# Attention's stacking transfers issued by SyncE instead of ScalarE, and the sums over states placed ahead of the replication of dt on TensorE

### Which function is being tuned?

```python
# attention over a row or a column: 8 heads of 16, with a relative bias
q, k, v = conv1x1(x, qkv_w, qkv_b)             # per line of 224 tokens
y = softmax(q @ k.T * 16**-0.5 + bias) @ v
...
# Mamba, 256 inner channels, 16 states
dt = softplus(dt_r @ W_dt + b_dt)
def step(h, inp):
    dt_t, B_t, C_t, x_t = inp
    dA = exp(dt_t[:, :, None] * A)
    h = dA * h + (dt_t * x_t)[:, :, None] * B_t[:, None, :]
    y = einsum('bds,bs->bd', h, C_t)           # the sum over states
    return h, y
y = (y + D * xc) * silu(z)
return y @ W_out
```

### What does the change do?

The thirteen small DMAs per pair move from ScalarE's stream to SyncE's, whose loop now runs pair by pair: stacking for pair m + 2, a slice of a block's load, a slice of a block's store, then the lift for pair m + 1. A block's load and its store are each cut into seven DMAs, one per pair. In the Mamba stages `sum_states` stands ahead of `replicate` in TensorE's order, in every fourth slot; the sums, the replications and their waits are otherwise as they were.

```diff
--- before.py
+++ after.py
@@ -824,15 +824,15 @@
                     if not last:
                         for step in due(steps, u):
                             step(c + 1, 1 - p)
-                    for v in replicas(u):
-                        m, unit = chunk_of(c, v)
-                        if v < UNITS or not last:
-                            replicate(m, p if v < UNITS else 1 - p, unit)
                     if u % 4 == 2:
                         if u >= 10:
                             sum_states(c, p, (u - 10) // 4)
                         elif not first:
                             sum_states(c - 1, 1 - p, (u + UNITS - 10) // 4)
+                    for v in replicas(u):
+                        m, unit = chunk_of(c, v)
+                        if v < UNITS or not last:
+                            replicate(m, p if v < UNITS else 1 - p, unit)
                     if u == plan["out"] and not first:
                         project_out(c - 1, 1 - p)
 
@@ -846,7 +846,7 @@
 
 ATTN_SLOTS = dict(
     line1=0, queries=3, keys=7, values=9, line0=9, maxima=10,
-    stack=0, queries_out=6, first=8, values_out=9, finish=10, second=12, lift=12,
+    queries_out=6, first=8, values_out=9, finish=10, second=12,
     keys_out=7, split=8, norm1=8, rests=8, spread=9, third=11, norm0=15, scores=9)
 
 
@@ -883,6 +883,7 @@
     Q_PARTS, K_PARTS = (0, 0, 1, 1, 2, 0), (0, 1, 0, 1, 0, 2)
     NUM, DEN = 0, 1
     STACKS = 4
+    SLICES, LATE = 7, 3
 
     with ExitStack() as ctx:
         def sb(name, shape, dt=F32):
@@ -1015,28 +1016,62 @@
                     return dram[:, first_row:first_row + SIDE, b * BLOCK:(b + 1) * BLOCK]
                 return dram[:, first_row + b * BLOCK:first_row + (b + 1) * BLOCK, :]
 
-            def load(b):
-
-                need(eng, blk_stored[b % BUFS], 16 * (b // BUFS))
-                eng.dma_start(xb[b % BUFS][:, :, :], part(x_dram, b, 0)).then_inc(blk_loaded[b % BUFS], 16)
-
-            load(0)
-            load(1)
-
+
+            rows_in = SIDE if vertical else BLOCK
+
+            def cut(a, k):
+                n = rows_in // SLICES
+                return a[:, k * n:(k + 1) * n, :]
+
+            def load(b, k):
+                if b >= BUFS:
+                    eng.wait_ge(blk_stored[b % BUFS], 16 * SLICES * (b // BUFS))
+                eng.dma_start(cut(xb[b % BUFS], k), cut(part(x_dram, b, 0), k)).then_inc(blk_loaded[b % BUFS], 16)
+
+            def store(b, k):
+                eng.wait_ge(line_out, PB * (b + 1))
+                eng.dma_start(cut(part(out_dram, b, 1), k), cut(xb[b % BUFS], k)).then_inc(blk_stored[b % BUFS], 16)
+
+            def stack_parts(n, q):
+                eng.wait_ge(part3_ready, n + 1)
+
+                need(eng, t_filled, 16 * (n - STACKS + 1))
+                need(eng, s_filled, 16 * (n - 1))
+                for t in (0, 1):
+                    for g, part in enumerate(K_PARTS if t else Q_PARTS):
+                        eng.dma_start(st[q][HD * g:HD * g + HD, t, :, :],
+                                      parts[q % 2][:, part, t, :]).then_inc(stacked[q % 2], 16)
+
+            def lift(n, q):
+                eng.wait_ge(m_ready, n + 1)
+                need(eng, t_filled, 16 * (n - STACKS + 1))
+                eng.dma_start(st[q][KROWS:LROWS, 0, :, :], mxs[q % 2][:, :]).then_inc(lifted[q % 2], 16)
+
+            for k in range(SLICES):
+                load(0, k)
             eng.wait_ge(consts, CONSTS)
             eng.wait_ge(setup, SETUP)
-            load(2)
-            eng.dma_start(out_dram[:, 0, :], zero_row[:, :]).then_inc(edge_stored, 16)
-            eng.dma_start(out_dram[:, SIDE + 1, :], zero_row[:, :]).then_inc(edge_stored, 16)
-            for b in range(BLOCKS):
-                eng.wait_ge(line_out, PB * (b + 1))
-                eng.dma_start(part(out_dram, b, 1), xb[b % BUFS][:, :, :]).then_inc(blk_stored[b % BUFS], 16)
-                if b + BUFS < BLOCKS:
-                    load(b + BUFS)
+            for m in range(-2, PAIRS):
+                if has(m + 2):
+                    stack_parts(m + 2, (m + 2) % STACKS)
+                b, k = m // PB, m % PB
+                if m == -2:
+                    for j in range(SLICES):
+                        load(1, j)
+                    eng.dma_start(out_dram[:, 0, :], zero_row[:, :]).then_inc(edge_stored, 16)
+                    eng.dma_start(out_dram[:, SIDE + 1, :], zero_row[:, :]).then_inc(edge_stored, 16)
+                if m >= 0 and k < SLICES and b + 1 < BLOCKS and b != 1:
+                    load(2 if b == 0 else b + 1, k)
+                if b >= 1 and LATE <= k < LATE + SLICES:
+                    store(b - 1, k - LATE)
+                if has(m + 1):
+                    lift(m + 1, (m + 1) % STACKS)
+            for k in range(SLICES):
+                store(BLOCKS - 1, k)
 
             eng.wait_ge(edge_stored, 32)
             for p in range(BUFS):
-                eng.wait_ge(blk_stored[p], 16 * len(range(p, BLOCKS, BUFS)))
+                eng.wait_ge(blk_stored[p], 16 * SLICES * len(range(p, BLOCKS, BUFS)))
 
 
         @block.gpsimd
@@ -1092,11 +1127,11 @@
                             take(n + ahead, (n + ahead) % 2, buf, 2 * (r + ahead))
                         elif not last:
 
-                            need(eng, blk_loaded[(b + 1) % BUFS], 16 * ((b + 1) // BUFS) + 16)
+                            need(eng, blk_loaded[(b + 1) % BUFS], 16 * SLICES * ((b + 1) // BUFS + 1))
                             take(n + ahead, (n + ahead) % 2, nxt, 2 * (r + ahead - PB))
                     put(n, n % 2, buf, 2 * r)
 
-            eng.wait_ge(blk_loaded[0], 16)
+            eng.wait_ge(blk_loaded[0], 16 * SLICES)
             for n in range(2):
                 take_q(n, n % 2, xb[0], 2 * n)
                 take_v(n, n % 2, xb[0], 2 * n)
@@ -1122,21 +1157,6 @@
                     need(eng, pv_done, 2 * m - 1 + u // 8)
                 eng.activation(pt[:, u, :, :], psT[u % 2][0:HALF, :, :], ACT.Exp).then_inc(p_ready, 1)
 
-            def stack_parts(n, q, t):
-
-                need(eng, part3_ready, n + 1)
-
-                need(eng, t_filled, 16 * (n - STACKS + 1))
-                need(eng, s_filled, 16 * (n - 1))
-                for g, part in enumerate(K_PARTS if t else Q_PARTS):
-                    eng.dma_start(st[q][HD * g:HD * g + HD, t, :, :],
-                                  parts[q % 2][:, part, t, :]).then_inc(stacked[q % 2], 16)
-
-            def lift(n, q):
-                need(eng, m_ready, n + 1)
-                need(eng, t_filled, 16 * (n - STACKS + 1))
-                eng.dma_start(st[q][KROWS:LROWS, 0, :, :], mxs[q % 2][:, :]).then_inc(lifted[q % 2], 16)
-
             def queries(n):
                 need(eng, q_filled, n + 1)
 
@@ -1174,8 +1194,6 @@
                 for u in range(16):
                     if has(m):
                         exponential(m, u)
-                    if u in (at_slot["stack"], at_slot["stack"] + 1) and has(m + 2):
-                        stack_parts(m + 2, (q + 2) % STACKS, u - at_slot["stack"])
                     if u == at_slot["queries_out"] and has(m + 3):
                         queries(m + 3)
                     if u == at_slot["first"] and has(m + 3):
@@ -1186,8 +1204,6 @@
                         finished(m - 1, 1 - p)
                     if u == at_slot["second"] and has(m + 3):
                         second_parts(m + 3, 1 - p)
-                    if u == at_slot["lift"] and has(m + 1):
-                        lift(m + 1, (q + 1) % STACKS)
 
             run(eng, iteration)
```

### What did one profiled run look like?

One profiled execution on the slowest core, in us unless ns is written; L12 is line 12 of the kernel. 1 busy time (PEld: TensorE's weight loads), 2 busy tenths in 40 slices (PEclk: granted clock), 3 DMA queues, 4 the chain that ended last, 5 costly groups with the idle time before them and its releaser, 6 DMA issues. The chain is left out here.

```text
span 26526.1 us, 443130 instructions
## 1 busy us (share of the span) xinstructions
PE 20856.2 (79%) x104302; PEld 7926.0 (30%) x104302; DVE 22639.4 (85%) x27363; ACT 15641.8 (59%) x24791; POOL 18246.7 (69%) x15394
## 2 busy tenths in 40 slices
PE   7888788888777777777777777777777777777777
PEld 3444344443222222222222222222342222222222
DVE  6666667778999999998999999999868888888888
ACT  4444444433666666666666666666666666666666
POOL 0000111113999999998889898989748888888888
PEclk9999899999999999998999999999889899989999
DMA  5444777642111111111111111111241111111111
GB/s 83 77 78 69 79 76 78 73 84 89 34 35 35 34 35 35 35 34 35 37 37 37 37 36 37 37 37 36 77 148 31 31 31 31 31 32 31 31 31 30
DMA packets 1429763, 1301.90 MB, mean 49 GB/s; under 512 B 635313, under 2 KB 1057457, under 8 KB 1425905
## 3 DMA queue, kind: packets, MB, share of 16 engines
q1 hardware_dynamic: 1027904, 946.32, 15.1%
q10 hardware_dynamic: 393120, 313.27, 9.1%
q0 software_dynamic: 7056, 25.69, 0.2%
HBM read 303.02 MB, written 206.05 MB: 19 GB/s over the span
## 5 line engine op out<-in xcount | busy, mean ns | idle before, releaser
L442 POOL TENSOR_TENSOR chunked_hc<-chunked_hs,chunked_cc 128x512 f32<-128x512 f32 x3136 | 3930.6, 1272 | 848.4 <-PE chunked_psY L812 794.2
L442 POOL TENSOR_TENSOR backward_hc<-backward_hs,backward_cc 128x512 f32<-128x512 f32 x3136 | 3935.4, 1271 | 566.3 <-PE backward_psY L812 428.5
L442 POOL TENSOR_TENSOR forward_hc<-forward_hs,forward_cc 128x512 f32<-128x512 f32 x3136 | 3929.9, 1272 | 349.1 <-PE forward_psY L812 252.4
L664 DVE TENSOR_TENSOR_SCAN chunked_hs<-chunked_da,chunked_hs,chunked_psX 128x512 f32<-128x512 f32 x3136 | 3974.2, 1270 | 0.0
L661 DVE TENSOR_TENSOR_SCAN backward_hs<-backward_da,backward_hs,backward_psX 128x512 f32<-128x512 f32 x3136 | 3972.7, 1269 | 0.0
L664 DVE TENSOR_TENSOR_SCAN forward_hs<-forward_da,forward_hs,forward_psX 128x512 f32<-128x512 f32 x3136 | 3971.0, 1269 | 0.0
L561 ACT ACTIVATE chunked_da<-chunked_psD,chunked_decay 128x512 f32<-128x512 f32 x3136 | 2087.0, 682 | 1145.2 <-PE chunked_psD L791 995.1
L561 ACT ACTIVATE backward_da<-backward_psD,backward_decay 128x512 f32<-128x512 f32 x3136 | 2078.3, 683 | 1067.5 <-PE backward_psD L791 1061.5
L649 DVE TENSOR_TENSOR chunked_psX<-chunked_bb,chunked_psX 128x512 f32<-128x512 f32 x3136 | 2121.2, 679 | 679.1 <-PE chunked_psX L799 651.6
L561 ACT ACTIVATE forward_da<-forward_psD,forward_decay 128x512 f32<-128x512 f32 x3136 | 2076.7, 683 | 974.0 <-PE forward_psD L791 961.2
L649 DVE TENSOR_TENSOR backward_psX<-backward_bb,backward_psX 128x512 f32<-128x512 f32 x3136 | 2114.6, 677 | 441.1 <-PE backward_psX L799 428.5
(11 more groups left out here) (342 smaller groups left out, 44727.0 us busy)
## 6 DMA issues: line engine op xcount, KB each, us to landing
ah_st<-ah_parts ACTq DMA_DIRECT2D x1344, 112.0 KB, 4.7
av_st<-av_parts ACTq DMA_DIRECT2D x1344, 112.0 KB, 5.0
forward_stack<-forward_parts SPq DMA_DIRECT2D x2352, 64.0 KB, 2.0
backward_stack<-backward_parts SPq DMA_DIRECT2D x2352, 64.0 KB, 2.0
chunked_stack<-chunked_parts SPq DMA_DIRECT2D x2352, 64.0 KB, 2.0
le_hin<-h_att SPq DMA_DIRECT2D x28, 1120.0 KB, 5.8
le_vin<-v_att SPq DMA_DIRECT2D x28, 1120.0 KB, 5.7
forward_xin<-x SPq DMA_DIRECT2D x98, 257.0 KB, 2.7
```

The costliest lines, as they stand in the source:

```text
L442: eng.tensor_tensor(hc[:, u % SUMS, :], hs[:, u, :], cc[p][:, :], ALU.mult).then_inc(c_done, 1)
L664: eng.tensor_tensor_scan(hs[:, u, :], da[:, u % DECAYS, :], source[:, :], hs[:, u, T - 1:T], ALU.mult, ALU.add).then_inc(scan_done, 1)
```

### How long did it take before?

| stretch of the span | us | PE busy | DVE busy | ACT busy | POOL busy | clock | DMA share |
|---|---|---|---|---|---|---|---|
| 0 to 5400 (attentions, start of the next stage) | 5400.00 | 4288.54 | 3736.32 | 2514.12 | 573.96 | 0.92 | 0.60 |
| 6500 to 12500 (forward) | 6000.00 | 4736.64 | 5681.38 | 4026.78 | 5659.33 | 0.93 | 0.13 |
| 12500 to 18500 (backward) | 6000.00 | 4606.01 | 5484.12 | 3750.01 | 5349.64 | 0.90 | 0.13 |
| 19800 to 26500 (chunked) | 6700.00 | 5296.23 | 5842.19 | 4210.87 | 5670.52 | 0.91 | 0.12 |

### Did it help?

The edit saved 4.4% of the run time.

The kernel after takes 25377.71 us (median of two runs, 25358.77 to 25396.65) against 26558.1 us: a ratio of 0.9556, with a 95% interval of 0.9514 to 0.9597.

What follows compares the result with a forecast made beforehand. TensorE, held up by ScalarE, was taken to bound the attentions, and VectorE to set the Mamba stages' pace. From 26558 us, 400 for attentions and 300 for Mamba were subtracted: about 25860 us, range 25450 to 26250.

Steps and rivals of the forecast that it cites:

- how much of the filled time reaches the end: Mamba stages: perhaps 40% of some 740 us filled with sums reaches VectorE, about 300 us over three stages.
- The first factor: Mamba stages: a quarter of TensorE's 2951 us idle before replications of dt, some 740 us, can be filled with sums.
- Attentions, forecast 400 us: Both attentions: transfers issued by SyncE cost ScalarE nothing; with lift and blocks, about 400 us gained.
- Most of TensorE's waits for exponentials: Attentions: most of TensorE's 1.7 us wait per pair goes, about 350 us for 224 pairs.
- The lift and the blocks: Attentions: lift leaves once the maxima are there, blocks no longer move in bursts; 50 us added.
- The lift behind slices: Attentions, slower case: lift lands 8 us late in half of 224 pairs; with dt delayed, about 27100 us; slower 0.03.
- GpSimd behind the sums: Mamba stages: where TensorE waits for GpSimd (427 us), the replication of dt is now held up, costing little.

### Why the prediction had the main mechanisms and too small a sum

**The main cause, outright.** TensorE works in program order. In a few slots of each Mamba chunk it stood 0.5 to 2.3 us before the replication of dt, for a bank that ScalarE had not drained, and only then did the sum over states of about 1 us. With the sum ahead, that wait is filled. TensorE's idle time before the replications fell by 834.5 us (2951.3 to 2116.8), and the three Mamba stages became 704 us shorter, of the 1170 us by which the spans differ. With the attentions untouched and the sums ahead only in the slots where TensorE had stood, three or four of eight, the kernel gained 806 us, no less than the 704 of the Mamba stages. With the attentions untouched and the sums ahead everywhere, but GpSimd and VectorE made to wait for the replication that follows the sum, it gained 744 us. So a release ahead of the replication is not what counts. The other 466 us came in the attentions, where ScalarE no longer issues thirteen transfers per pair.

Two slots in the backward stage show it. Before, the replication waits and the sum follows:

```profile
14014.76 0.39 PE L791 MATMUL backward_psD<-backward_stack,backward_lanes 96*128 96x512 bf16 x1 [1.39 <-ACT backward_da L561]
14015.08 1.06 PE L812 MATMUL backward_psY<-backward_hc,backward_w 128*32 128x512 f32 x8
14016.08 0.60 PE L799 MATMUL backward_psX<-backward_stack,backward_lanes 96*128 96x512 bf16 x2
```

After, the sum stands in the wait, of which 0.40 us are left, and the next psX follows at once:

```profile
14036.70 1.06 PE L812 MATMUL backward_psY<-backward_hc,backward_w 128*32 128x512 f32 x8
14038.16 0.39 PE L791 MATMUL backward_psD<-backward_stack,backward_lanes 96*128 96x512 bf16 x1 [0.40 <-ACT backward_da L561]
14038.39 0.59 PE L799 MATMUL backward_psX<-backward_stack,backward_lanes 96*128 96x512 bf16 x2
```

**The step that failed: how much of the filled time reaches the end.** The prediction took a quarter of TensorE's 2951 us of idle time before the replications as fillable, 740 us, and let 40% of it reach VectorE, 300 us. The first factor was near (834.5 us), the second was not: the stages became 704 us shorter. The 40% rested on no row, and VectorE's waits for psX were the only ones that were looked at. VectorE, which sets the pace, shows what was left out. Over the three stages, from first to last sum, its idle time fell by 617 us and its busy time by 86 us. The idle time before its products, mostly for psX, fell by 296 us, almost the 300 of the forecast. That is luck, as it fell by 99 and 254 us in forward and backward and rose by 56 us in chunked. The prediction put at nothing that VectorE's gate (`yv`) waits for the sums themselves, and that in chunked its centring (`cen`) waits for ScalarE. Total us, times and longest, first before, then after:

```profile
DVE chunked_cen L619 <- ACT chunked_sq L534: 110.4, 47, 6.4
DVE chunked_yv L628 <- PE chunked_psY L812: 100.2, 83, 2.5
...
DVE backward_yv L628 <- PE backward_psY L812: 65.1, 96, 2.5
...
DVE forward_yv L628 <- PE forward_psY L812: 59.5, 92, 2.5
```

```profile
DVE backward_yv L628 <- PE backward_psY L812: 13.2, 63, 2.5
DVE forward_yv L628 <- PE forward_psY L812: 11.6, 48, 2.5
...
DVE chunked_cen L619 <- ACT chunked_sq L534: 6.4, 1, 6.4
DVE chunked_yv L628 <- PE chunked_psY L812: 2.5, 1, 2.5
```

The gates waited 197 us less, the centring 104 us less. The latter fell as much with the attention part alone, so it belongs to the stall told below. Why VectorE was busy 86 us less is open. The fall of TensorE's idle time and the gain go together in the sum of the stages, not in each: 258.4 us of idle time against 177.6 us gained in forward, 248.0 against 327.8 in backward, 328.1 against 198.9 in chunked.

**Attentions, forecast 400 us, measured 466.** That ScalarE's issues held up TensorE was right: they had taken 3.85 + 3.80 us of a pair, and with the issues off ScalarE and the blocks in slices the attentions became 466 us shorter. The terms were not right in size. Most of TensorE's waits for exponentials was to go, 350 us; they fell by 272 us. The lift and the blocks were to give 50 us; the waits for the lift fell by 47 us, and pauses of TensorE for which the profile shows no wait fell by 36 us, while its waits for VectorE's maxima grew by 30 us. The prediction put at nothing that TensorE's matmuls take less time at a higher granted clock: the clock rose from 0.92 to 0.96 in the row attention and from 0.95 to 0.97 in the column attention, and its busy time fell by 86 and 55 us. So the nearness of 400 to 466 is partly luck. The clock rose when no wait for an exponential was longer than 0.7 us (3.5 before) and, in the row attention, none for the lift longer than 0.9 us (7.4 before); in the row attention 25 pauses of up to 4.0 us without a seen wait stayed. With the blocks in slices alone, which gave 100 us, TensorE's busy time did not fall (4317 us over both attentions, 4313 before). That the shorter waits raised the clock was not tested by itself.

**The lift behind slices, feared in part.** The prediction said that the lift would now stand behind block slices in one queue. In the column attention TensorE waited 148.5 us for it before and 148.1 us after, as if nothing had happened. But with the slices on SyncE and the lift still on ScalarE it waited 76.0 us. So in that attention the slices took off 72 us, and sharing SyncE gave them back. In the row attention it is 56.0 against 56.8 us: no loss.

**GpSimd behind the sums, forecast to cost little.** The prediction took 427 us, by which TensorE's weight loads for the sums had waited for GpSimd, as the place where the replication of dt is now held up. That idle time did not stay small: in the kernel after it is 586 us (the same view; us, times):

```profile
  POOL backward_hc L442: 252.2, 237
  POOL forward_hc L442: 195.1, 281
  POOL chunked_hc L442: 138.9, 187
```

The stages became shorter all the same. With the sums ahead only where TensorE had stood, it is 401 us, and the Mamba stages are 47 us shorter than in the kernel after; that the one causes the other isn't shown.

**What was not foreseen: a stage that the attention change doesn't touch.** The attention part alone shortened the chunked stage from 6708.3 to 6567.3 us. Before, ScalarE stalled 46 times for about 4.2 us at the start of that stage's loop body, 191 us in all. Its program is 378 instructions shorter without the issues. With 378 idle instructions put back ahead of the loop, the stall was back 46 times and the stage took 6737.8 us. The Trainium skill (Runtime: NRT & Kernel Launch, section Instruction fetch mechanics) says that a taken branch whose target isn't in the two 16 KiB pages at hand has to fetch it before going on. The trace shows a pause of about 4.2 us once per round at the head of the body, which fits; that it is a fetch is argued, not shown.

**Why the parts don't add up.** The attention part alone gains 652 us. The Mamba part alone was not run as it stands; its two variants, the sums ahead only where TensorE had stood and the sums ahead with the report held back, gain 806 and 744 us. Together that would be some 1400 to 1460, and 1180 came. Most of the difference lies in the chunked stage. There the removed stall alone gives 141 us and the new order alone, with the stall still present, 207 to 211 us, but both together 199 us, some 150 us less than the two added. Forward and backward are another 25 to 36 us longer in the kernel after than in the two variants. In the chunked stage the two gains overlap; which wait hides which was not followed up.

### What carries over to other kernels?

In an in-order engine, look for the instruction that waits, and for work behind it whose inputs are long ready. Swap the two in those slots; here the swap in the other slots brought nothing. Price it by the idle time that it fills, and count every wait of the pace-setting engine for this one: here its waits for the sums fell by 197 us beside those for psX.

An engine that computes shouldn't issue small transfers in the middle of its chain when another stands idle: here one issue cost about 0.64 us of ScalarE, twelve times per pair. But look at what the transfers then stand behind: the lift lost 72 us behind slices in one of the two attentions.

When a change shortens or lengthens an engine's program, compare all stages, not only those it touches; here a loop further on lost a stall at its head.

When two totals before and after are compared, they have to come from the same view: TensorE's waits for GpSimd stand at its weight loads, and its matmuls alone show next to none of them (6.9 us before).

### What did the hardware show that was not expected?

- The stall of about 4.2 us at the head of the chunked loop on ScalarE depends on where the loop lies in that engine's program: 46 times with 378 more instructions ahead of it, never without them. It cost 141 us with the old order of TensorE, and nothing that could be read with the new one (6497.6 and 6501.3 us with the stall, 6509.4 without).
- Matmuls that fill 32 columns each and go to different quarters of a bank overlap: eight in a row took 1.06 us, six took 1.06 us and two took 1.04 us. Cutting a sum in two cost 581 us of TensorE time in the 784 sums of the forward stage, 0.74 us each. The Trainium skill (TensorE: Matmul & The Clock Gate, section Part 3: Packing small matmuls) describes this packing, with 2.38 times the speed for three column tiles; this trace agrees in kind, with eight matmuls in the time of two.
- In the kernel before, after waits of 2.1 and 2.3 us the same eight matmuls took 1.94 us instead of 1.06, as at the lower of TensorE's two levels, 1.2 instead of 2.4 GHz; after a wait of 1.39 us they took 1.06. So a wait on TensorE can cost more than itself.
